# Softmax bytes transposed two to a word, widened on GpSimd, in an attention and mixture-of-experts kernel

## The chip, the core and the metric

One core of a Trainium2 chip runs the whole program in one launch. The metric is the device time in microseconds. The profile names the engines PE (TensorE matmuls), PEld (TensorE weight loads), DVE (VectorE), ACT (ScalarE), POOL (GpSimd) and SP (SyncE, which here only issues DMAs).

## What is computed

2048 tokens of width 256 go through a gated cross attention with 16 heads of 16, and then through a router and 32 experts, of which each token takes 4, plus one shared expert. Queries, keys, values and the softmax are rounded to 8-bit steps:

```python
q = _fq_sym(q, axis=-1); k = _fq_sym(k, axis=-1); v = _fq_sym(v, axis=2)
attn = jnp.einsum('bhqd,bhkd->bhqk', q, k)
attn = jax.nn.softmax(attn, axis=-1)
attn = _fq_unsigned(attn, axis=-1)          # steps of max / 255
out = jnp.einsum('bhqk,bhkd->bhqd', attn, v)
x = x + tanh(g_xattn) * (out @ Wp + bp)
logits = layernorm(x) @ router_w.T
scores = sqrt(softplus(logits)); top 4 of scores + expert_bias
x = x + tanh(g_ffn) * (sum over the 4 experts of weight * swiglu + shared swiglu)
```

## The kernel before

The tokens are 16 tiles of 128 queries. A unit is one tile and one head: 256 units, each with 128 queries against 2048 keys. Since the row maximum is subtracted first, the byte of a probability is round(exp(s - max + ln 255)), written as an 8-bit integer.

**The attention loop** runs over steps `i` from 0 to `U + LAG_V`, written out once for each engine in the same order. In step `i` TensorE computes the scores of unit `i` four times 512 keys (L559) into two alternating banks, and VectorE takes the maximum of each (L825), and every second unit the maximum over the four for two units at once (L856). GpSimd turns it into the exponent's bias, by two small instructions for two units (L762, L764). Three steps later (`LAG_X`) TensorE computes the same scores again for ScalarE, which writes exp as bytes (L635), two activations of 1024 keys a unit. The bytes go into the low byte of 16-bit words that were filled with 0x6400 beforehand (L740): read as half floats these are 1024 plus the byte. SP then issues one DMA transpose a unit, 128x2048 words into `pT` (L872). Six steps behind (`LAG_V`) TensorE multiplies the transposed blocks by the values, 16 matmuls of 16 columns (L597), and takes off the 1024 by 8 more (L600), which multiply a constant -1024 by pair sums of the values, `v_corr`. These sums are made in the setup by TensorE and VectorE (L433 to L437). The word buffer is a ring of 3, `pT` one of 4.

**Slots.** Each step has four slots between the pieces above, in which the rest of a tile's work is placed by number, `first_slot(t)` being behind the tile's last unit. Slots 2 to 33 are the output projection, the residual, the layer norm and the router's logits; the layer norm's reciprocal root is a bit trick with three Newton steps, in `helper_post`, slots 12 to 21. From slot `ROUTE` = 34 on the router follows for one tile at a time: sigmoid-like scores by a polynomial, another Newton root, top 4, ranks, and four indirect DMAs that scatter the tokens' numbers into the lists of their experts (L730). For tiles 0 to 14 the helper's small instructions run on GpSimd, for the last tile on VectorE. Every one of them waits for the one before (`InOrder.then`).

**Expert weights** come by 33 loads of 384 KB on the same SP queue, in the place of queries no longer needed, from the second tile on. Behind the attention the expert stage runs: shared expert tiles, a list of tiles per expert, gathers by indirect DMA, three matmul layers in f32, scattered rows added at the end. `dve_find_tiles` begins when the last tile is routed.

Of the kernel before, what the change touches and what calls it, by code (L numbers as in the profile page):

```python
# [17 lines left out]
P = 128  # L18
ROUND = 1.5 * 2.0 ** 23
OFFSET = 1024.0  # L20
# [14 lines left out]
def build(nc, io):  # L35
# [14 lines left out]
    with ExitStack() as ctx:  # L50
# [55 lines left out]
        v_corr = sb("v_corr", [P, NT // 2, D], F16)  # L106
        minus_offset = sb("minus_offset", [P, P], F16)
# [25 lines left out]
        ones_b = sb("ones_b", [P, 2], BF16)  # L133
        vs_hi = vT[0:2, 0, 0:D].bitcast(F16)
        vs_lo = vT[0:2, 1, 0:2 * D]

        def bank(k):
            return banks[:, k, :]
# [6 lines left out]
        consts, zeroed, zero_corr = sem("consts"), sem("zeroed"), sem("zero_corr")  # L145
# [5 lines left out]
        sum_mm, sum_s = sem("sum_mm"), sem("sum_s")  # L151
# [7 lines left out]
        def sp_setup():  # L159
            sync.dma_start(x_sb[:], io["x"].rearrange("(n p) d -> p n d", p=P)).then_inc(ld_x, 16)  # L160
            for src, dst in ((io["wq"], wq), (io["wkv"], wkv)):
# [3 lines left out]
            sync.wait_ge(zero_corr, 1)  # L165
            sync.dma_start(io["slots"].rearrange("(p n) o -> p (n o)", p=P),
                           v_corr[:].rearrange("p n d -> p (n d)").bitcast(F32)[:, 0:E * REGION // P]
                           ).then_inc(slots_clear, 16)

        def pool_setup():  # L170
# [17 lines left out]
            gpsimd.memset(v_corr[:], 0.0)  # L188
            gpsimd.memset(minus_offset[:], -OFFSET).then_inc(zero_corr, 1)
# [57 lines left out]
        def pe_setup():  # L247
# [29 lines left out]
            for n in range(ITEMS):  # L277
                if n + 2 < ITEMS:
                    pe_project(n + 2)
                if 2 <= n < 2 + NT // 4:  # L280
# [6 lines left out]
                    for m in range(4):  # L287
                        for c in range(C):
                            ins = tensor.transpose(tb[:, (2 * m + c) * P:(2 * m + c + 1) * P],
                                                   vTi[:, c, (4 * g + m) * P:(4 * g + m + 1) * P], ident_b[:])  # L290
                    ins.then_inc(v_mm4, 1)
                if 2 + NT // 4 <= n < 2 + NT // 2:
                    g = n - 2 - NT // 4
                    k = 6 + g % 2
                    if g == 0:
                        tensor.wait_ge(v_s4, NT // 4)
                    if g >= 2:
                        tensor.wait_ge(sum_s, g - 1)
                    for m in range(4):
                        ins = tensor.matmul(bank(k)[0:2, (m // 2) * D:(m // 2 + 1) * D], ones_b[:],  # L300
                                            v_int[:, 4 * g + m, :], start=(m % 2 == 0), stop=(m % 2 == 1))
                    ins.then_inc(sum_mm, 1)
# [4 lines left out]
        def act_turn_item(n):  # L307
            for m in range(2):
# [7 lines left out]
                if n == KEYS and m == 0:  # L316
                    scalar.wait_ge(zeroed, 1)
                    scalar.wait_ge(v_gone, 1)
# [47 lines left out]
        def dve_setup():  # L366
            vector.memset(q4[:], 0.0).then_inc(q4_clear, 1)
            dve.then(vector.memset(ones_b[:], 1.0))
# [17 lines left out]
            for n in range(ITEMS):  # L386
# [37 lines left out]
                if 2 + NT // 4 <= n < 2 + NT // 2:  # L424
                    g = n - 2 - NT // 4
                    sums = bank(6 + g % 2)[0:2, :]
                    if g == 0:
                        vector.wait_ge(v_round, 1)
                        vector.wait_ge(zero_corr, 1)
                        vector.wait_ge(slots_clear, 16)  # L430
                        vector.wait_ge(consts, 1)
                    vector.wait_ge(sum_mm, g + 1)
                    dve.then(vector.tensor_copy(vs_hi, sums))  # L433
                    vector.tensor_tensor(vs_lo, sums, vs_hi, ALU.subtract).then_inc(sum_s, 1)
                    vector.wait_ge(sum_s, g + 1)
                    dve.then(vector.tensor_scalar(vs_lo, vs_lo, ident[0:2, 1:2], None, ALU.mult))
                    dve.then(vector.scalar_tensor_tensor(  # L437
                        out=v_corr[0:2, 2 * g:2 * g + 2, :].rearrange("p n d -> p (n d)"), in0=vs_hi,
                        scalar=ident[0:2, 0:1], in1=vs_lo, op0=ALU.mult, op1=ALU.add))
# [852 lines left out]
```

## Time and profile before

| | us |
|---|---|
| median of 3 runs | 1303.0 (1300.68 to 1304.94) |
| profiled execution | 1300.56 |
| its span | 1299.3 |
| setup, to the first maximum | 150.7 |
| attention loop, to the last maximum | 825.8 |
| rest of the last tiles, and the experts | 322.8 |

Busy over the span: TensorE 1028.4 us (79%), VectorE 998.6 (77%), ScalarE 804.8 (62%), GpSimd 555.1 (43%). Busy shares are means over stages with different limits, so they are to be read with the waits and by stretches. A row of a group of instructions gives line, engine, operation, what is written and read, shapes, count, busy time, the mean of one, and the idle time of the engine ahead of them with what ended it.

### The profile page before, as it was taken

To read this page: it belongs to the slowest core of one execution; us is meant where nothing else is said; L and a number is where in the kernel's file an instruction comes from. 1 tells how busy PE (TensorE), PEld (TensorE's weight loads), DVE (VectorE), ACT (ScalarE), POOL (GpSimd) and SP (SyncE) were. 2 spreads that over 40 slices of the span, in tenths; PEclk is the share of its full clock that TensorE was granted. 3 is DMA by queue.
4 is the path that set the end of the run, shared out by engine and by line. 5 is a ranking of instruction groups with operands and counts; after the bars stand their busy time and mean duration, and the time that the engine had idled before them with its cause. 6 is when DMAs were issued, how large, how long until landed. Compare 5 with 4: busy or idle time off the path is not lost.

```text
span 1299.3 us, 28123 instructions
## 1 busy us (share of the span) xinstructions
PE 1028.4 (79%) x9983; PEld 614.9 (47%) x9983; DVE 998.6 (77%) x2226; ACT 804.8 (62%) x1455; POOL 555.1 (43%) x1387
## 2 busy tenths in 40 slices
PE   4978688989889888888788798877886389999700
PEld 2555344544445444444444454444444267888500
DVE  5679798989889787888788887877773677666743
ACT  0455598978778787788688787866773034555200
POOL 9163301434443353344334433434334265554476
PEclk9989699989899899999999998989896689999955
DMA  4000099999999999999999999999999035555344
GB/s 163 9 1 1 1 179 174 205 165 180 185 182 182 160 166 188 178 174 199 154 189 182 171 172 170 180 155 164 166 168 250 7 110 147 163 163 154 103 130 125
DMA packets 569085, 192.19 MB, mean 148 GB/s; under 512 B 540163, under 2 KB 558979, under 8 KB 568692
## 3 DMA queue, kind: packets, MB, share of 16 engines
q1 hardware_dynamic: 558418, 167.05, 72.2%
q0 software_dynamic: 9712, 20.95, 6.3%
q10 hardware_dynamic: 818, 2.39, 0.5%
q8 instruction: 82, 1.34, 0.4%
q14 instruction: 55, 0.45, 0.1%
HBM read 39.16 MB, written 16.96 MB: 43 GB/s over the span
## 4 chain that ended last, share of the span: by engine, by line
PE 32%; DMA 30%; DVE 18%; ACT 9%; POOL 6%; issue 5%; DVEq 0%; ACTq 0%; POOLq 0%
DMA pT<-words 26%; PE banks L559 11%; DVE hmax L825 8%; ACT words L635 7%; PE banks L988 7%; PE banks L1002 3%; DMA pT<-y_rows,y_i 3%; PE banks L597 2%; POOL pT L1226 2%; PE banks L968 2%; PE banks L534 1%; DMA x_sb<-in_x 1%; PE banks L274 1%; PE banks L600 1%; DVE root_t L376 1%
## 5 line engine op out<-in xcount | busy, mean ns | idle before, releaser
L825 DVE TENSOR_REDUCE hmax<-banks 128x1 f32<-128x512 f32 x1024 | 652.8, 682 | 97.7 <-PE banks L559 94.1
L635 ACT ACTIVATE words<-banks,nbias,sq 128x1024 uint8<-128x1024 f32 x512 | 615.2, 1205 | 173.0 <-DMA pT<-words 95.2
L559 PE MATMUL banks<-arena 128*128 128x512 bf16 x2048 | 566.6, 395 | 33.2 <-DVE hmax L825 25.0
L597 PE MATMUL banks<-arena,pT 128*128 128x16 bf16 x4096 | 231.3, 170 | 90.4 <-DMA pT<-words 89.7
L559 PEld LDWEIGHTS banks<-arena 128*128 128x128 bf16 x2048 | 166.4, 100 | 258.4 <-DVE hmax L825 167.4
L597 PEld LDWEIGHTS banks<-arena,pT 128*128 128x128 f16 x4096 | 211.0, 97 | 139.7 <-DMA pT<-words 118.6
L600 PE MATMUL banks<-v_corr,minus_offset 128*128 128x16 f16 x2048 | 202.4, 169 | 0.0
L600 PEld LDWEIGHTS banks<-v_corr,minus_offset 128*128 128x128 f16 x2048 | 167.6, 97 | 51.0 <-issue 4.7
L762 POOL TENSOR_TENSOR nb_t<-umax,neg_sq 128x2 f32<-128x2 f32 x128 | 25.1, 196 | 324.8 <-DVE umax L856 211.9
L1202 POOL DMA_INDIRECT pT<-x_norm,v_corr x95 | 93.9, 988 | 69.5 <-PE banks L968 61.7
L1043 ACT ACTIVATE words<-words 128x128 f32<-128x128 f32 x111 | 34.4, 309 | 128.9 <-DVE words L1070 128.9
L988 PE MATMUL banks<-arena,pT 128*128 x380 | 100.9, 389 | 0.0
L635 ACT ACTIVATION_READ_ACCUMULATOR words<-banks,nbias,sq 128x1 f32 x512 | 99.1, 194 | 0.0
L1070 DVE TENSOR_SCALAR words<-banks 128x256 f32<-128x256 f32 x111 | 46.9, 423 | 52.2 <-PE banks L988 50.3
L1002 PE MATMUL banks<-arena 128*128 (+1 forms) x222 | 71.1, 404 | 13.6 <-DVE arena L1083 13.2
L730 POOL DMA_INDIRECT slots<-token,pos_i x64 | 66.0, 1032 | 35.1 <-DVE pos_i L714 18.6
L1226 POOL DMA_INDIRECT pT<-y_rows,y_i x64 | 61.1, 954 | 37.6 <-DMA y_rows<-words 18.4
L988 PEld LDWEIGHTS banks<-arena,pT 128*128 128x128 f32 x380 | 66.6, 196 | 5.7
L1171 DVE SCALAR_TENSOR_TENSOR x_sb<-pT,share,x_sb 128x256 f32<-128x256 f32 x64 | 30.8, 484 | 43.0 <-DMA pT<-y_rows,y_i 42.6
L1002 PEld LDWEIGHTS banks<-arena 128*128 128x128 f32 x222 | 40.5, 196 | 28.0 <-DVE arena L1083 14.2
L1038 ACT COPY pT<-banks 128x256 f32<-128x256 f32 x95 | 35.7, 375 | 18.8 <-PE banks L968 18.8
L968 PE MATMUL banks<-ident,pT 128*128 128x128 f32 x190 | 37.9, 283 | 5.1 <-DMA pT<-x_norm,v_corr 5.1
(258 smaller groups left out, 1148.1 us busy)
## 6 DMA issues: line engine op xcount, KB each, us to landing
arena<-in_experts SPq DMA_DIRECT2D x33, 384.0 KB, 6.2
y_rows<-words SPq DMA_DIRECT2D x95, 128.0 KB
pT<-words SPq DMA_TRANSPOSE x256, 5.0
x2T<-in_ctxT ACTq DMA_DIRECT2D x1, 2048.0 KB, 9.8
x_sb<-in_x SPq DMA_DIRECT2D x1, 2048.0 KB, 14.6
x_norm<-xn SPq DMA_DIRECT2D x16, 128.0 KB, 2.5
out_y<-x_sb SPq DMA_DIRECT2D x16, 128.0 KB, 2.5
pT<-x_norm,v_corr POOLq DMA_INDIRECT x95, 3.1
```

The source lines that it names most:

```text
L559: return tensor.matmul(out, qT[:, t, h, :], kT[:, h // 2, k0:k0 + 512], start=True, stop=True)
L597: ins = tensor.matmul(bank(7)[:, cols], pT[:, v % NB, kt, :], v_int[:, kt, cols], start=(kt == 0), stop=(kt == NT - 1))
L600: tensor.matmul(bank(7)[:, cols], minus_offset[:], v_corr[:, kt // 2, cols], start=False, stop=False)
L635: scalar.activation(bytes_of[:, a % NW, half * (T // 2):(half + 1) * (T // 2), 0:1], banks[:, b0:b0 + 2, :].rearrange("p m (n o) -> p (m n ...
L730: gpsimd.indirect_dma_start(out=io["slots"], out_offset=bass.IndirectOffsetOnAxis(ap=pos_i[:, t, k:k + 1].bitcast(U32), axis=0), in_=token ...
L825: vector.tensor_reduce(hmax[:, u % MR, m:m + 1], bank(j % 2), AX.X, ALU.max).then_inc(s_max, 1)
L968: ins = tensor.transpose(bank(j % 2)[:, c * P:(c + 1) * P], xg[:, g % NX, c * P:(c + 1) * P], ident[:])
L988: ins = tensor.matmul(bank(b)[:, 0:2 * I], src[:, c, :], w, start=(c == 0), stop=(c == C - 1))
L1002: tensor.matmul(bank(6 + j % 2)[:, 0:D], hidT[:, j % R, :], w, start=True, stop=True).then_inc(t_down, 1)
L1070: vector.tensor_scalar(gu[:, q, :], bank(b)[:, 0:2 * I], 7.0, -7.0, ALU.min, ALU.max).then_inc(t_clip, 1)
L1202: gpsimd.indirect_dma_start(out=xg[:, g % NX, :], out_offset=None, in_=io["x_norm"], in_offset=bass.IndirectOffsetOnAxis(ap=rows_i[:, g:g ...
L1226: gpsimd.indirect_dma_start(out=yg[:, m % NG, :], out_offset=None, in_=io["y_rows"], in_offset=bass.IndirectOffsetOnAxis(ap=y_i[:, m:m + 1 ...
```

## The change

The bytes of two neighbouring keys now stand in one 16-bit word, so that a unit's transpose moves 128x1024 words. What comes out has the two bytes of a pair side by side; GpSimd copies them as bf16 into two separate runs of 128 per block (`pool_widen`), one step ahead of the value matmuls, which come a step later than before (`LAG_V` 7). The values are laid out in the setup so that a block holds every second key. The 1024 offset, its sums, the correction matmuls and the fill of the words go. The transposed bytes are a ring of 4, the widened `pT` one of 3.

The exponent's bias is made on VectorE, one tensor_scalar with a per-partition factor a unit, two together in every second step. The layer norm's reciprocal root is moved to VectorE for all tiles. The router runs for tiles 0 to 3, 4 to 7, 8 to 11, 12 to 14 and 15, each group behind its last tile, with the small instructions on [128, n, 32] in place of [128, 32]; the maxima for the top 4 stay one a tile, and the scatters are spread over slots, 8 apart (4 and 2 in the last two groups). The clearing of the lists takes its zeros from the query buffer.

```diff
+        NW, NP, NB, MR = 3, 4, 3, 8
+        words = room[:, 0:NW * T // 4].bitcast(U8).rearrange("p (b t) -> p b t", b=NW)
+        word_pairs = room[:, 0:NW * T // 4].bitcast(U16).rearrange("p (b t) -> p b t", b=NW)
...
-        LAG_X, LAG_V = 3, 6
+        LAG_X, LAG_C, LAG_V = 3, 6, 7
...
+        CLOSE = 34
+        GROUPS = [(t0, min(G, NT - 1 - t0)) for t0 in range(0, NT - 1, G)] + [(NT - 1, 1)]
+        GAPS = [8] * (len(GROUPS) - 2) + [4, 2]
...
-                        if half == 0:
-                            tensor.wait_ge(*turned(v))
-                            if h == 0 and t > 0:
-                                tensor.wait_ge(n_out, t)
+                        tensor.wait_ge(s_wide, v + 1)
+                        if half == 0 and h == 0 and t > 0:
+                            tensor.wait_ge(n_out, t)
                         for kt in range(half * NT // 2, (half + 1) * NT // 2):
-                            ins = tensor.matmul(bank(7)[:, cols], pT[:, v % NB, kt, :], v_int[:, kt, cols],
+                            ins = tensor.matmul(bank(7)[:, cols], pT[:, v % NB, kt // 2, kt % 2, :], v_int[:, kt, cols],
                                                 start=(kt == 0), stop=(kt == NT - 1))
-                            if kt % 2 == 0:
-                                tensor.matmul(bank(7)[:, cols], minus_offset[:], v_corr[:, kt // 2, cols],
-                                              start=False, stop=False)
...
                         scalar.activation(
-                            bytes_of[:, a % NW, half * (T // 2):(half + 1) * (T // 2), 0:1],
-                            banks[:, b0:b0 + 2, :].rearrange("p m (n o) -> p (m n) o", o=1), ACT.Exp,
+                            words[:, a % NW, half * (T // 2):(half + 1) * (T // 2)],
+                            banks[:, b0:b0 + 2, :].rearrange("p m n -> p (m n)"), ACT.Exp,
...
+        def pool_widen(u):
+            gpsimd.wait_ge(*turned(u))
+            if u >= NB:
+                gpsimd.wait_ge(s_pv, u - NB + 1)
+            gpsimd.tensor_copy(pT[:, u % NB].rearrange("p c s q -> p c q s"), bytes_T[:, u % NP]).then_inc(s_wide, 1)
...
+                if 0 <= i - LAG_C < U:
+                    pool_widen(i - LAG_C)
...
-                    gpsimd.tensor_tensor(nb_t[:, two], umax[:, two], neg_sq[:, t, h:h + 2], ALU.mult).then_inc(s_neg, 1)
-                    gpsimd.wait_ge(s_neg, u // 2 + 1)
-                    gpsimd.tensor_scalar(nbias[:, two], nb_t[:, two], LN255, None, ALU.add).then_inc(s_bias, 1)
...
+                elif s == 12:
+                    vector.wait_ge(mv_s, t + 1)
+                    dve.then(vector.tensor_scalar(v, mean_var[:, 1:2], 1e-5, None, ALU.add))
                 elif s == 14:
-                    vector.wait_ge(v_eps, t + 1)
-                    vector.tensor_scalar(r.bitcast(I32), v.bitcast(I32), 1, None, ALU.arith_shift_right).then_inc(seed1, 1)
+                    dve.then(vector.tensor_scalar(r.bitcast(I32), v.bitcast(I32), 1, None, ALU.arith_shift_right))
+                elif 15 <= s <= 21:
+                    newton(dve.then, vector, s - 15, r, v, small[:, 2:3], rstd_s)
...
+        def dve_bias(u):
+            t, h = divmod(u, H)
+            if u % 2 == 0:
+                if u >= MR:
+                    vector.wait_ge(s_exp, 2 * (u + 1 - MR) + 2)
+                vector.wait_ge(s_two, u // 2 + 1)
+            vector.tensor_scalar(nbias[:, u % MR:u % MR + 1], umax[:, u % MR:u % MR + 1], neg_sq[:, t, h:h + 1], LN255,
+                                 ALU.mult, ALU.add).then_inc(s_bias, 1)
...
+                    if half == 0 and i % 2 == 0 and 2 <= i <= U:
+                        dve_bias(i - 2)
+                        dve_bias(i - 1)
...
-                    if a >= NB:
-                        sync.wait_ge(s_pv, a - NB + 1)
-                    sync.dma_start_transpose(pT[:, a % NB, :, :], word_f16[:, a % NW, :]).then_inc(s_turn[a % NB], 16)
+                    if a >= NP:
+                        sync.wait_ge(s_wide, a - NP + 1)
+                    sync.dma_start_transpose(pairs_T[:, a % NP], word_pairs[:, a % NW]).then_inc(s_turn[a % NP], 16)
```

## Rows read from the trace of the kernel before

**Rows 1.** The page: the span, the transposes' queue, and their issues.

```profile
span 1299.3 us, 28123 instructions
...
q1 hardware_dynamic: 558418, 167.05, 72.2%
...
pT<-words SPq DMA_TRANSPOSE x256, 5.0
```

**Rows 2.** Busy time by stretches: bounds, length, engines, granted clock, DMA share, GB/s.

```profile
242.90:975.80 732.90, 626.81 (x7388) 339.37 (x7387) 612.13 (x1232) 570.49 (x939) 291.90 (x1064) 0.96 1.06 175
552.80:601.70 48.90, 43.44 (x530) 23.76 (x528) 43.57 (x90) 40.66 (x68) 20.86 (x76) 1.00 1.05 184
```

**Rows 3.** Waits from 220 to 975.8 us: us in total, times, longest.

```profile
ACT words L635 <- DMA pT<-words: 88.9, 56, 6.1
DVE hmax L825 <- PE banks L559: 86.1, 110, 5.8
PE banks L597 <- DMA pT<-words: 79.2, 51, 6.1
```

**Rows 4.** VectorE's waits in the stretch from 552.8 to 601.7 us.

```profile
DVE hmax L825 <- PE banks L559: 2.2, 5, 0.7
DVE norm L840 <- POOL norm L750: 1.1, 1, 1.1
DVE xn L787 <- POOL small L654: 1.0, 1, 1.0
```

**Rows 5.** Groups of instructions by form, whole span.

```profile
L600 PE MATMUL banks<-v_corr,minus_offset 128*128 128x16 f16 x2048 | 202.4, 169 | 0.0
...
L730 POOL DMA_INDIRECT slots<-token,pos_i x64 | 66.0, 1032 | 35.1 <-DVE pos_i L714 18.6 <-issue 8.4 <-POOL small L650 7.8
...
L762 POOL TENSOR_TENSOR nb_t<-umax,neg_sq 128x2 f32<-128x2 f32 x128 | 25.1, 196 | 324.8 <-DVE umax L856 211.9 <-ACT words L635 110.8
...
L206 POOL COPY q<-q 128x512 bf16<-128x512 bf16 x8 | 4.9, 610 | 24.5 <-DVE q L408 24.5
```

**Rows 6.** VectorE's timeline at the loop's ends and the last root: start, length, instruction.

```profile
150.70 1.29 DVE L825 TENSOR_REDUCE hmax<-banks 128x1 f32<-128x512 f32 x2 [2.01 <-PE banks L559]
...
973.35 3.10 DVE L825 TENSOR_REDUCE hmax<-banks 128x1 f32<-128x512 f32 x5
...
997.48 0.15 DVE L664 TENSOR_SCALAR small<-mean_var 128x1 f32<-128x1 f32 x1
...
1000.16 0.16 DVE L654 TENSOR_TENSOR small<-small 128x1 f32<-128x1 f32 x1
```

**Rows 7.** VectorE's timeline in the setup, 91 to 108 us.

```profile
91.75 2.66 DVE L397 TENSOR_SCALAR sk<-amax 128x32 f32<-128x32 f32 x1
...
95.55 0.43 DVE L404 TENSOR_SCALAR quant<-quant 128x512 f32<-128x512 f32 x1
...
99.64 1.43 DVE L437 SCALAR_TENSOR_TENSOR v_corr<-xn,ident 2x512 f16<-2x512 f16 x1
...
101.83 0.18 DVE L397 TENSOR_SCALAR sk<-amax 128x32 f32<-128x32 f32 x1
...
103.16 0.85 DVE L404 TENSOR_SCALAR keys<-keys 128x512 f32<-128x512 f32 x1
...
104.38 0.67 DVE L433 CAST xn<-banks 2x512 f16<-2x512 f32 x1
...
106.93 0.74 DVE L437 SCALAR_TENSOR_TENSOR v_corr<-xn,ident 2x512 f16<-2x512 f16 x1
```

**Rows 8.** GpSimd's timeline in the same stretch.

```profile
90.86 3.51 POOL L196 MEMSET arena<- 128x4096 bf16 x1
...
102.57 1.15 POOL L202 TENSOR_TENSOR quant<-kfull,q 128x512 f32<-128x512 f32 x1 [2.04 <-ACT q L359]
```

**Rows 9.** GpSimd's timeline behind the loop: router of tile 14, then the last norm.

```profile
977.44 0.25 POOL L677 TENSOR_TENSOR w<-w 128x32 f32<-128x32 f32 x1
...
988.69 0.22 POOL L750 TENSOR_TENSOR norm<-psums 128x16 f32<-128x16 f32 x1
```

More of the change, by code:

```diff
@@ L616, in act_post @@
                                 half_a.rearrange("p (c t) -> p c t", c=C)).then_inc(x2T_s, 1)
[L617 to L619 removed]
+            for g, t0, n, o in routes(slot):
+                if o == 2:
+                    scalar.wait_ge(absl_s, g + 1)
+                    scalar.activation(w2[:, 0:n], w1[:, 0:n], ACT.Exp).then_inc(exp_s, 1)
         def act_attention():
[L622 removed]
             for i in range(U + LAG_V):
@@ L717, in pool_post @@
+                alu.tensor_scalar(pos_i[:, ts], top_keys[:, ts, 0:K], -1.0, BIG, ALU.mult,
+                                  ALU.add).then_inc(pos_s if t0 + n < NT else pos_last, 1)
         def pool_post(slot):
-            for t, s in posts(slot):
-                if t < NT - 1:
-                    helper_post(pool, gpsimd, t, s)
-                if s in range(ROUTE + 43, ROUTE + 50, 2):
-                    k = (s - ROUTE - 43) // 2
-                    if k == 0:
-                        if t < NT - 1:
-                            gpsimd.wait_ge(pos_s, t + 1)
+            for g, t0, n, o in routes(slot):
+                if t0 + n < NT:
+                    helper_post(pool, gpsimd, g, t0, n, o)
+                if o >= 43 and (o - 43) % GAPS[g] == 0 and (o - 43) // GAPS[g] < K * n:
+                    m, k = divmod((o - 43) // GAPS[g], K)
+                    if o == 43:
+                        if t0 + n < NT:
+                            gpsimd.wait_ge(pos_s, g + 1)
@@ L797, in dve_post @@
+                    vector.tensor_copy(logit[:, t - GROUPS[g][0]], half_a[:, 0:E]).then_inc(logit_s, 1)
+            for g, t0, n, o in routes(slot):
+                if t0 + n == NT:
+                    helper_post(dve, vector, g, t0, n, o)
                 if o == 0:
-                    vector.wait_ge(logit_s, t + 1)
-                    vector.scalar_tensor_tensor(out=w1[:], in0=logit[:], scalar=-1.0, in1=logit[:],
+                    vector.wait_ge(logit_s, t0 + n)
+                    vector.scalar_tensor_tensor(out=w1[:, 0:n], in0=logit[:, 0:n], scalar=-1.0, in1=logit[:, 0:n],
@@ L895, in build @@
         pool_attention()
-        room = words[:].rearrange("p b t -> p (b t)").bitcast(F32)
         R, NY = 4, 3
```

281 lines of the change are left out of this document (120 added, 161 removed).

## The prediction, made before the changed kernel was built or run

> **What bounds the kernel now.** I read the page first, then the waits, then busy time by stretches of sixteen units, and last the single instructions. A unit is one head of one token tile (256 of them), a stretch is the 16 units of a tile. The page shows a span of 1299.3 us, and that the SP queue, which carries the transposes, fills 72.2% of all 16 DMA engines over the whole span; a transpose needs 5.0 us from issue to landing [rows 1]. The attention loop runs from the first row maximum at 150.7 us to the last, which ends at 976.5 [rows 6]. Inside it the DMA share is 1.06, so the DMA engines always have something pending, while VectorE is busy 612.1 of 732.9 us and GpSimd only 291.9 [rows 2]. The waits say what that does: in 756 us TensorE stood 79.2 us and ScalarE 88.9 us until a transpose landed, in 51 and 56 pieces of up to 6.4 us, and VectorE in turn 86.1 us for TensorE's scores [rows 3].
>
> From 242.9 to 975.8 us there are 223 units, 13.94 stretches, of 52.6 us each. The stretch from 552.8 to 601.7 took 48.9 us at a granted clock of 1.00, against 0.96 as the mean [rows 2]: no long transpose wait, so no TensorE pause behind which the clock fell. In it VectorE idles 4.3 us [rows 4] and works the rest. So with DMA out of the way VectorE is the bound. Its unit: five maxima in 3.10 us, the last 0.68 long, are 0.605 apart [rows 6], 2.42 a unit; the pair maximum adds some 0.25 every second unit; 2.55 on average, 40.8 a stretch. The other 3.8 us of the stretch (48.9 less 40.8 less 4.3) is per-tile work.
>
> **The change part by part.** All sums are against the profiled execution, 1300.6 us (span 1299.3 and 1.3 around it), 2.4 below the median of 1303.0.
>
> *Half the transposed words.* Each transpose moves 128x1024 two-byte words in place of 128x2048. The share of the DMA engines falls to a bit over half, so the waits of rows 3 and the clock drops behind them should go. Worth: 52.6 less 48.9 is 3.7 us a stretch, times 13.94, 51.6 us. In the undisturbed stretch VectorE still waited 2.2 us for scores [rows 4]; I give 1.3 of it to transposes, 18 us in all (0 to 30). Together -70. Next in line is VectorE, which the change also gives more work.
>
> *Correction matmuls gone.* 2048 matmuls of 16 columns leave TensorE [rows 5]. At most 202.4 us of overlapped busy time; but VectorE waits for TensorE only those 2.2 us a stretch once DMA is aside, so I take 0 beyond the item above. In the setup four groups of VectorE instructions go; one runs from 104.38 to 107.67, 3.3 us, of which some 0.6 it was held [rows 7], so 2.7 each and 11 in all; part of that was beside GpSimd's key splitting. I take -8 (-4 to -12). The fill of the word buffer, off the path, is 0. ScalarE writes the same 1024 bytes per activation, now packed: 0.
>
> *Exponent's bias on VectorE.* It adds 256 instructions of 128x1 on the bound engine. Between 0.07 (such an instruction 0.15 long, overlapped by 0.08 like the maxima) and 0.15 (not overlapped) [rows 6]; I take 0.11: +28 (18 to 38). GpSimd loses its two small ones, which were off the path.
>
> *Reciprocal root on VectorE.* Fifteen dependent instructions of 128x1 a tile. The last tile has them there now: from 997.48 to 1000.16 are 14 steps, 0.19 each [rows 6], so 2.9 us, plus 0.08 of lost overlap at each of nine places between maxima: 3.6, less the one that was there and its idle: 3.3. Fifteen tiles: +50 (43 to 54). In return the wait for GpSimd's result, 1.0 us a stretch [rows 4], goes: -14. The wait for the norm, 1.1 us, came because the router's chain stood ahead of it on GpSimd; that is now so in one tile of four: -12.
>
> *Widening on GpSimd.* 2048 elements a unit, from bytes to bf16, read in sequence, written alternately to two runs 256 bytes apart. No such instruction is in the trace. Lower bound: one-input copies of 512 elements took 0.61 us [rows 5]; a 128x2 one 0.196, so about 0.19 is fixed and an element costs 0.82 ns: 1.87 us. Upper bound: two-input instructions of 512 elements took 1.15 us [rows 8], 1.9 ns an element, so 4.0 us. I take 1.87: it too has one input. With 0.7 us a unit for the rest (four scatters a tile of 1.03 us [rows 5] and their gaps, the router, the norm) GpSimd needs 2.6 of VectorE's some 2.9. It gets through, as long as the widening stays under 2.3 us; that is the threshold of the third rival. The order on GpSimd is fixed: behind a waiting widening stand the tile's norm, the router and the scatters; behind a late one stand TensorE's value matmuls one unit on.
>
> *The shared path of VectorE and GpSimd.* In the setup a VectorE tensor_scalar of 128x32 takes 0.18 us; started inside a GpSimd memset of 3.51 us it took 2.66, until that ended; a 128x512 one took 0.85 in place of 0.43 inside a GpSimd instruction; a two-input one 1.43 in place of 0.74 [rows 7, 8]. The maxima, which read PSUM, show nothing of it. Now GpSimd is in a widening about two thirds of the time, and the fifteen root instructions of a tile, nine of them with two SBUF inputs, are new on VectorE. They stand at ten slots between maxima, two and a half units. In each, VectorE gets through one maximum (0.6) and then, at the next slot, stands for the rest of the widening, 1.1 us: 2.8 a tile, +42 for fifteen (0 to 60). Whether the 128x1 bias with one input is caught too no row shows; I take no, since the rows have only larger ones held, and it is the first rival.
> The Trainium skill, "SBUF — State Buffer", section on who interferes with whom, says the same of both kinds: a VectorE instruction with two SBUF inputs against a GpSimd one that reads SBUF, and any in a two-port mode, wait for the other's whole instruction; by that rule the change pays on every root instruction that meets a widening, and the trace agrees (2.66 against 0.18 us).
>
> *Router for four tiles at once.* The VectorE part is about even. On GpSimd the chain of 33 instructions took 11.3 us for one tile [rows 9], 0.34 each. At 128x128 a two-input one grows by 96 elements of 1.9 ns to 0.52; so some 17 us per group in place of four times 11.3. But it stands in five units, which also hold five widenings (9.8 with their gaps): 27 us against 14.5 of VectorE's. GpSimd can run ahead of TensorE by up to 3.7 us (three buffers), and other stalls cover part; I take 6 us a group for the three groups inside the loop, +18 (0 to 36).
>
> *The end.* Tiles 12 to 14 share a group that falls after the last maximum. Now the chain there is 11.3 us and already holds up the last norm [rows 9]; at 128x96 it is 15, with seven widenings (13) between: 28 in place of 14, less the transposes' 4 us no longer waited for: +10 (0 to 16). Its twelve scatters of 1.3 us hide under the last tile's own chain. The expert stage is untouched.
>
> Sum: -70 -8 +28 +50 -14 -12 +42 +18 +10 = +44, or 1345 us.
>
> **The rivals.**
> 1. *The bias is caught by the widening too.* For: every one-input SBUF instruction in rows 7 that met GpSimd was held. Against: none has one element. It comes 1.2 us into every second unit, where I expect a widening under way, and then waits up to 1.3 us. About 0.35 us a unit net of what it overlaps: +90, 1435 us.
> [...]
> 2. *Faster: the two engines hardly meet and GpSimd's lead covers the router.* If the widenings start right behind the value matmuls, and so fall beside maxima, the 42 goes, and with a lead of 3.7 us the 18 too: 1285 to 1303 us, I take 1292. For: nothing holds a PSUM maximum. Against: ten slots in a row can't all miss a widening.
> 3. *GpSimd becomes the bound.* It decides from 2.3 us per widening. At 2.9 (the middle of the bounds) a unit takes 3.7 us, the loop 947 in place of 826, with setup and end 1425; at 4.0 a unit takes 4.8 and the kernel 1700.
> The Trainium skill, "GPSIMD Engine Reference", section 7, reckons about 1.9 cycles an element for kernels there, an estimated 3.4 us for 2048 at the page's 1.2 GHz, and so would give this rival; the copies of rows 5, under one cycle an element at that clock, are against it.
> 4. *The change doesn't do what it says:* the transposes cost by the partition and not by the word, so DMA stays the bound. Then nothing is gained and the additions partly hide in DMA waits: 1350. I give it little: the queue's 558418 packets [rows 1] are 2048 a transpose and a rest, one per 256 bytes, and the bytes halve.
>
> **How the numbers follow.** Forecast 0.36, rival 1 0.22, rival 2 0.20, rival 3 0.17, rival 4 and the rest 0.05. The predicted time is the forecast's, 1345 us. Range 1285 to 1450: it takes in rival 2 but its lower edge, rival 1, and the lower half of rival 3; some 0.08 below and 0.11 above stay out. A measurement of this kernel can tell about 0.3%, 4 us. Faster by more: three quarters of rival 2 and a bit of the rest, 0.18; within: the upper end of rival 2 and the lowest sums of the forecast, 0.08; slower: 0.74.
>
> **What would show it.** DMA share of the loop near 0.6 and waits for transposes under 20 us: the first step right. Widening at 1.9 us each: GpSimd's price right; over 2.3 and the wait of TensorE for GpSimd the longest in the list: rival 3. Root instructions with a mean well over 0.16 us, many ending with a widening: the shared path. A bias mean over 0.3 us: rival 1. Maxima unit by unit at 2.7 outside root and router: VectorE the bound. The forecast falls most easily by the widening's length, and next by how the widenings lie to the root slots.

## The result and the profile after

The changed kernel takes 3022.9 us (median of four runs, 3022.2 to 3026.0) against 1304.0 for the kernel before on the same chip (1300.7 to 1310.7): 2.317 times as long, 95% interval 2.308 to 2.327. The forecast was 1345 us, with a range of 1285 to 1450.

The page of the changed kernel: its span, busy time by engine, GpSimd, granted clock and DMA share in 40 slices, the transposes' queue, the costliest groups, and the transposes' time to landing.

```profile
span 3024.7 us, 24071 instructions
...
PE 1327.6 (44%) x7908; PEld 651.3 (22%) x7908; DVE 1702.4 (56%) x2631; ACT 819.9 (27%) x1444; POOL 2680.8 (89%) x745
...
POOL 5479999999999999999999999999999999985547
PEclk9766565656566656565565656665666565557995
DMA  2011111111111111111111111111111111112544
...
q1 hardware_dynamic: 296274, 99.94, 15.3%
...
L714 POOL CAST room<-room 128x2048 bf16<-128x2048 uint8 x256 | 2336.1, 9335 | 106.6 <-PE banks L577 87.6
...
L626 DVE TENSOR_TENSOR small<-small 128x1 f32<-128x1 f32 x48 | 277.6, 5783 | 0.1
L633 DVE TENSOR_TENSOR small<-small 128x1 f32<-128x1 f32 x32 | 202.6, 6331 | 1.1
...
L760 DVE TENSOR_SCALAR xn<-x_sb,mean_var,small 128x256 f32<-128x256 f32 x16 | 126.5, 7908 | 0.0
...
room<-room SPq DMA_TRANSPOSE x256, 3.0
```

The transposes did what the diff says: 296274 packets on their queue in place of 558418 (262144 fewer, 1024 for each of the 256 transposes), landing after 3.0 us in place of 5.0 [rows 1]. But the widening (L714) takes 9.3 us, not 1.87, and GpSimd is full from end to end. Busy time by stretches, columns as in rows 2, from the loop's first maximum to its last:

```profile
152.70:2646.70 2494.00, 1001.76 (x6246) 411.86 (x6245) 1403.42 (x1795) 660.65 (x1048) 2369.25 (x458) 0.61 0.16 31
```

GpSimd works 2369 of 2494 us, where it had 292 of 733 [rows 2]. VectorE has no more work than forecast, yet the profile gives it 1403 us: being held counts as busy (with the same instructions and short widenings, in `e1_runs` below, it is 810). The clock granted to TensorE, which idles most of the time, fell from 0.96 to 0.61. The waits from 400 to 2400 us:

```profile
ACT room L612 <- PE banks L540: 1477.4, 349, 23.9
PEld banks L577 <- POOL room L714: 761.2, 133, 10.6
PE banks L577 <- POOL room L714: 668.7, 133, 9.7
...
DVE hmax L806 <- PE banks L540: 614.4, 361, 9.8
```

The DMA waits of rows 3 are gone; TensorE's value matmuls wait for the widening, and everything else for TensorE. How the hold looks, from VectorE's timeline (start, length, instruction), and under it GpSimd's in the same stretch:

```profile
1005.95 0.16 DVE L627 TENSOR_TENSOR small<-small 128x1 f32<-128x1 f32 x1
1006.15 0.69 DVE L806 TENSOR_REDUCE hmax<-banks 128x1 f32<-128x512 f32 x1
1006.75 0.14 DVE L629 TENSOR_SCALAR small<-small 128x1 f32<-128x1 f32 x1
1006.93 8.52 DVE L633 TENSOR_TENSOR small<-small 128x1 f32<-128x1 f32 x1
1015.49 0.69 DVE L806 TENSOR_REDUCE hmax<-banks 128x1 f32<-128x512 f32 x1
```

```profile
1006.86 9.20 POOL L714 CAST room<-room 128x2048 bf16<-128x2048 uint8 x1 [1.14 <-PE banks L577]
...
1019.71 9.21 POOL L714 CAST room<-room 128x2048 bf16<-128x2048 uint8 x1 [2.85 <-PE banks L577]
```

The widening begins at 1006.86; the root's multiply with two SBUF inputs, sent off 0.07 us later, takes 8.52 us in place of 0.16 and ends 0.6 us ahead of the widening, and the next maximum comes after it. TensorE gets no bank free for new scores in that time, and GpSimd afterwards waits for TensorE (2.85 us). A unit takes 2494/255 = 9.8 us, slightly more than a widening.

### The profile page after: what moved, and what is told of

It reads as the page before. It is cut to its first block and busy times, and to the rows that moved or that the text cites. A ratio compares the mean times of both kernels' runs of the same rounds, so it can differ in the third digit from the quotient of the medians.

```text
span 3024.7 us, 24071 instructions
## 1 busy us (share of the span) xinstructions
PE 1327.6 (44%) x7908; PEld 651.3 (22%) x7908; DVE 1702.4 (56%) x2631; ACT 819.9 (27%) x1444; POOL 2680.8 (89%) x745
## 3 DMA queue, kind: packets, MB, share of 16 engines
q1 hardware_dynamic: 296274, 99.94, 15.3%
## 5 line engine op out<-in xcount | busy, mean ns | idle before, releaser
L714 POOL CAST room<-room 128x2048 bf16<-128x2048 uint8 x256 | 2336.1, 9335 | 106.6 <-PE banks L577 87.6
L540 PE MATMUL banks<-arena 128*128 128x512 bf16 x2048 | 874.9, 567 | 654.2 <-DVE hmax L806 650.5
L612 ACT ACTIVATE room<-banks,nbias,sq 128x1024 uint8<-128x1024 f32 x512 | 615.8, 1203 | 1834.9 <-PE banks L540 1833.9
L577 PE MATMUL banks<-arena,room 128*128 128x16 bf16 x4096 | 199.0, 177 | 899.1 <-POOL room L714 899.1
L577 PEld LDWEIGHTS banks<-arena,room 128*128 128x128 bf16 x4096 | 196.4, 109 | 1169.2 <-POOL room L714 1020.1
L626 DVE TENSOR_TENSOR small<-small 128x1 f32<-128x1 f32 x48 | 277.6, 5783 | 0.1
L633 DVE TENSOR_TENSOR small<-small 128x1 f32<-128x1 f32 x32 | 202.6, 6331 | 1.1
L1194 POOL DMA_INDIRECT room<-x_norm,spare x95 | 93.6, 985 | 69.8 <-PE banks L960 61.6
L760 DVE TENSOR_SCALAR xn<-x_sb,mean_var,small 128x256 f32<-128x256 f32 x16 | 126.5, 7908 | 0.0
L980 PE MATMUL banks<-arena,room 128*128 x380 | 100.6, 388 | 0.0
L612 ACT ACTIVATION_READ_ACCUMULATOR room<-banks,nbias,sq 128x1 f32 x512 | 98.3, 192 | 0.0
```

The costliest lines, as they stand in the source:

```text
L540: return tensor.matmul(out, qT[:, t, h, :], kT[:, h // 2, k0:k0 + 512], start=True, stop=True)
L577: ins = tensor.matmul(bank(7)[:, cols], pT[:, v % NB, kt // 2, kt % 2, :], v_int[:, kt, cols], start=(kt == 0), stop=(kt == NT - 1))
L612: scalar.activation(words[:, a % NW, half * (T // 2):(half + 1) * (T // 2)], banks[:, b0:b0 + 2, :].rearrange("p m n -> p (m n)"), ACT.Exp ...
L626: then(alu.tensor_tensor(t1, y, y, ALU.mult))
L633: then(alu.tensor_tensor(y, y, t1, ALU.mult))
L714: gpsimd.tensor_copy(pT[:, u % NB].rearrange("p c s q -> p c q s"), bytes_T[:, u % NP]).then_inc(s_wide, 1)
```

## The experiments

**Why 9.3 us? One line of the widening, and single copies.** The theory was that the order of the writes costs, the rival that it is bytes, or 2048 elements at some fixed price. `m1_copies` measures copies alone, `e1_runs` walks the same bytes run by run in the changed kernel:

```diff
-gpsimd.tensor_copy(pT[:, u % NB].rearrange("p c s q -> p c q s"), bytes_T[:, u % NP])
+gpsimd.tensor_copy(pT[:, u % NB], bytes_T[:, u % NP].rearrange("p c q s -> p c s q"))
```

> A kernel that leaves out the whole computation: it copies x to the output and, beside that, makes single copies of 2048 elements a partition, one after another, each waited for, on GpSimd (three times round), then two on VectorE and one on ScalarE (twice round). Theory P (the widening takes 9.3 us because it writes in runs of two elements 256 bytes apart): bytes to bf16 in sequence takes 1.9 us, with the source in steps of two and the destination in sequence 1.9 us too, bf16 to bf16 with the pairs pattern takes about 9 us like the bytes with it. Theory B (GpSimd is slow in turning bytes into bf16): bytes to bf16 takes about 9 us in every pattern, bf16 to bf16 in every pattern 1.9 us. Within theory P: if the run's length counts, rows of two with a gap of two are slow and single runs with 8 or 32 byte steps are fast; if the distance of neighbouring writes counts, the 32 byte steps are slow and the rows of two with a small gap are fast.

> The changed kernel with one line different: the widening walks the same bytes and the same destination run by run (reads in steps of two bytes, writes 128 in sequence) and not pair by pair. Theory P: a widening takes 1.9 us and the kernel 1345 us as forecast for that length (1285 to 1450). Theory B: the widening stays near 9 us and the kernel near 3000 us.

GpSimd's timeline in `m1_copies` (start, length, instruction); the names say the form, pairs being the changed kernel's:

```profile
6.08 1.89 POOL L35 CAST plain_u<-byte 128x2048 bf16<-128x2048 uint8 x1
8.03 9.20 POOL L35 CAST pairs_u<-byte 128x2048 bf16<-128x2048 uint8 x1
17.29 1.89 POOL L35 CAST step2in_u<-byte 128x2048 bf16<-128x2048 uint8 x1
...
21.21 9.20 POOL L35 COPY pairs_bf<-half 128x2048 bf16<-128x2048 bf16 x1
```

Type and reading don't matter: 2048 bytes or bfloat16, read in order or at every second place, take 1.89 us. Written in pairs to two runs they take 9.20. The other engines pay too: the pairs took 5.3 us on VectorE (1.23 plain) and 9.2 on ScalarE.

`e1_runs` measured 1377.0 us (two runs), 1.052 times before (1.045 to 1.059). One line of access patterns is worth 1646 of the 1719 us. Its page has the widening at my lower bound of 1.87 us (although its fixed part had been read from a row with two inputs, L762 [rows 5]):

```profile
L714 POOL CAST room<-room 128x2048 bf16<-128x2048 uint8 x256 | 483.9, 1896 | 253.3 <-DMA room<-room 159.2
```

**Which distance is far?** `m2_steps`, after it.

> A measurement of single operations; the computation of the reference is left out, the output is the input x. First, GpSimd copies of 2048 elements (bytes to bfloat16): six whose every write lies a fixed step behind the last (step_a to step_f: 4, 8, 16, 32, 64 and 256 bytes), and four that write two runs in turn at a distance of 16, 32, 64 and 128 bytes (alt_a to alt_d); the changed kernel's is 256 bytes, 9.2 us. One that reads 128 bytes apart in turn and writes in order (read_a); and the copy run by run on VectorE (run_v) and ScalarE (run_s). Theory A, a write costs more once it leaves the small block that the one before it was in: 1.9 us up to 16 to 32 bytes, 9 us from 64 bytes on, alternating or stepping alike; read_a 1.9, run_v 1.2 to 2.2, run_s under 3. Theory B, the turning back of the address costs: all steps near 2.4 us, all alternating ones 9.2 us. Then seven VectorE instructions, each sent while a GpSimd copy of 9.2 us is under way (tensor_scalar with one pointer scalar on 1, 4 and 128 elements: hold_a to hold_c, with two on 1: hold_d, tensor_tensor of two SBUF inputs on 1: hold_e, constants on 3 and 2 elements: hold_f, hold_g). Theory A of the hold: two SBUF inputs wait for the copy's end (7 to 8.5 us), even counts of one input too, a count of 1 not (hold_a, hold_d 0.1 to 0.3 us). Theory B: only 128 elements and two inputs are held, other short ones take under 0.3 us.

```profile
4.85 2.45 POOL L38 CAST step_a<-byte 128x2048 bf16<-128x2048 uint8 x1
7.36 4.71 POOL L38 CAST step_b<-byte 128x2048 bf16<-128x2048 uint8 x1
12.13 9.23 POOL L38 CAST step_c<-byte 128x2048 bf16<-128x2048 uint8 x1
...
39.32 9.28 POOL L38 CAST step_f<-byte 128x2048 bf16<-128x2048 uint8 x1
48.67 9.25 POOL L38 CAST alt_a<-byte 128x2048 bf16<-128x2048 uint8 x1
...
76.61 9.27 POOL L38 CAST alt_d<-byte 128x2048 bf16<-128x2048 uint8 x1
85.94 1.99 POOL L38 CAST read_a<-byte 128x2048 bf16<-128x2048 uint8 x1
87.97 1.23 DVE L38 CAST run_v<-byte 128x2048 bf16<-128x2048 uint8 x1 [87.97 <-POOL read_a L38]
89.23 1.90 ACT L38 CAST run_s<-byte 128x2048 bf16<-128x2048 uint8 x1 [87.22 <-DVE run_v L38]
...
91.29 9.20 POOL L58 CAST far<-byte 128x2048 bf16<-128x2048 uint8 x1
91.49 0.95 DVE L62 RECIPROCAL wide<-src 128x128 f32<-128x128 f32 x1 [2.29 <-POOL wide L57]
92.48 0.21 DVE L65 TENSOR_SCALAR hold_a<-src 128x1 f32<-128x1 f32 x1
...
101.67 8.14 DVE L67 TENSOR_SCALAR hold_b<-src 128x4 f32<-128x4 f32 x1
...
120.49 0.27 DVE L71 TENSOR_SCALAR hold_d<-src 128x1 f32<-128x1 f32 x1
...
129.79 7.51 DVE L73 TENSOR_TENSOR hold_e<-src,two 128x1 f32<-128x1 f32 x1
...
139.09 8.14 DVE L75 TENSOR_SCALAR hold_f<-src 128x3 f32<-128x3 f32 x1
```

Theory A in kind, but the reach is shorter than I had said: a step of 4 bytes costs 2.45 us, of 8 bytes 4.71, and from 16 bytes on 8.7 to 9.3, stepping up or alternating alike. Halving with each halved step is what one would see if every newly entered block of 16 bytes cost 9.2 us / 2048 = 4.5 ns; two elements and a gap of 4 bytes by turns took 1.89 us in `m1_copies`, which this would put at 2.3, so it is a rule of thumb. Reading far apart cost 0.1 us. In the hold theory A was right in all that it named, and theory B fell: a tensor_scalar on one element, with one or two pointer scalars, was not held, and on 2, 4 and 128 elements it was (8.1 to 8.2 us). On three, an odd count, of which theory A had said nothing, it was held too. The multiply of two SBUF inputs is let go 0.6 us before the copy's end, the held tensor_scalars only at its end. But one input and many elements are not enough to be held: the reciprocal of 128x128, one input from SBUF, was sent off 0.1 to 0.2 us into each of the seven copies and took 0.95 us every time, as long as the router's reciprocal of that shape in `e4_nowiden`, which has no widenings (0.94).

**The bias, and the root, alone on the kernel before.** `b1_bias` takes the bias to VectorE, `b2_bias_root` the inverse root as well.

```diff
+vector.tensor_scalar(nbias[:, u % MR:u % MR + 1], umax[:, u % MR:u % MR + 1], neg_sq[:, t, h:h + 1], LN255,
+                     ALU.mult, ALU.add).then_inc(s_bias, 1)
-gpsimd.tensor_tensor(nb_t[:, two], umax[:, two], neg_sq[:, t, h:h + 2], ALU.mult)
-gpsimd.tensor_scalar(nbias[:, two], nb_t[:, two], LN255, None, ALU.add)
```

> The kernel before with one part of the change alone: the exponent's bias on VectorE, two instructions of 128x1 in every second step, none on GpSimd. If such an instruction isn't held by GpSimd (it was not in the changed kernel, 204 ns each with a widening under way): +28 us if VectorE is the bound throughout, down to +5 us as far as it hides in the waits for transposes. If the handling by GpSimd was on the path: a gain of up to 10 us.

> The kernel before with two parts of the change: the bias and the layer norm's reciprocal root on VectorE. Over the run with the bias alone: +36 us (15 tiles of 3.3 us, less the 1.0 us wait for GpSimd that goes), down to 0 as far as it hides in DMA waits. GpSimd's instructions are 0.2 to 0.3 us here, so being held by them can add 3 us at most.

They measured 0.991 (0.989 to 0.994) and 0.987 (0.984 to 0.991) times before. Both are faster, by about 1%, where the terms gave +28 and +50; the root's own step lies within the noise. The instructions do cost what I had said: the unit between two tiles' work, 2.42 us in every second unit before, became 2.63, so 0.105 a unit. But time came back elsewhere. The unit that holds the layer norm's apply and the store of its output took 6.5 us (mean over the tiles), then 5.6 with the bias on VectorE and 3.7 with the root too; with the bias moved, two others fell by 0.8 and 0.5. The root itself shows in the two units where it now stands, which rose by 0.7 and 1.6 us: about what the 1.9 us in the other gave back. The waits from 220 to 975 us, first of `b1_bias`, then of `b2_bias_root`, against the 88.9 of rows 3:

```profile
ACT words L635 <- DMA pT<-words: 74.8, 54, 7.1
```

```profile
ACT words L635 <- DMA pT<-words: 44.5, 45, 5.3
```

Half of ScalarE's wait for transposes went without one word less being transposed. Why is open. One path offers itself in the order of the code: SP, which issues the transposes, waits for the layer norm's output before it stores it (line 887), the transposes stand behind that, and on GpSimd the root stood behind the bias's waits. The trace of the kernel before speaks against it:

```profile
589.48 3.06 SPq L872 DMA_TRANSPOSE pT<-words  x1
...
590.24 0.41 DVE L787 TENSOR_SCALAR xn<-x_sb,mean_var,small 128x256 f32<-128x256 f32 x1 [0.97 <-POOL small L654]
...
592.59 0.57 SPq L888 DMA_DIRECT2D x_norm<-xn  x1
```

The output is ready at 590.65, and the store is issued 1.9 us later, right behind a transpose that SP was still issuing. It is so in all fifteen tiles of the loop (0.8 to 7.5 us later), so SP was not kept waiting by it.

**Undoing one part of `e1_runs`.** Router for one tile at a time; root on GpSimd; no widening:

```diff
-G = 4
+G = 1
```

```diff
+if s == 12: gpsimd.tensor_scalar(v, mean_var[:, 1:2], 1e-5, None, ALU.add)
+elif 15 <= s <= 21: newton(pool.then, gpsimd, s - 15, r, v, small[:, 2:3], rstd_s)
```

```diff
-pool_widen(i - LAG_C)
-tensor.wait_ge(s_wide, v + 1)
+tensor.wait_ge(*turned(v))
```

> The version with the widening walked run by run (1377 us by two runs), with one thing undone: the router again for one tile at a time (its group size G 1 in place of 4, so fifteen groups on GpSimd and one on VectorE). Its page reads some 18 us more for each of the tiles 5, 9 and 13, in which a group of four is computed, than for their neighbours; I had forecast 6. Theory lumps: the steps of a group of four are four times as long in the same unit and VectorE, in order, takes them ahead of its maxima; one tile at a time lies in the slack, and 30 to 54 us come back: 1323 to 1347. Rival: it is the number of small instructions held by a widening that counts; they become four times as many, and the time stays or rises, 1370 to 1410.

> The version with the widening walked run by run, with one thing undone: the layer norm's inverse root is computed on GpSimd again, 11 instructions a tile, only its shift on VectorE. Theory of the forecast, the root on VectorE costs 50 us of its own and some 42 us by being held behind widenings, less 26 us of waits gone: 60 to 70 us come back, 1307 to 1320. Rival: in the kernel before, the same move measured 0.3% faster, so the root's own instructions cost nothing; only the hold counts, 6 tensor_tensor a tile of 0.58 us mean where they take 0.2 without a widening, some 35 us in 15 tiles: 1335 to 1345. Second rival: on GpSimd the chain queues behind widenings and arrives late for the layer norm's apply on VectorE, which waits: 1370 to 1400.

> The version with the widening walked run by run, without the widening: GpSimd does not write the bfloat16 weights, and TensorE multiplies a constant buffer in their place once the transposed words have landed, so the attention's values, and all that follows from them, are not computed; every instruction but the 256 widenings and every wait but theirs stays, and the ring of transposed words has 6 places in place of 4. It measures the rest of the change: transposes halved, bias and root on VectorE, router by groups. By the forecast's terms without hold and widening (1300.6 - 70 - 8 + 28 + 50 - 26 + 18 + 10) 1303. Theory now: the bias and the root cost nothing or less (they measured -0.9 and -0.4% in the kernel before), the transposes give up to 70, and the router's groups cost what they cost without a hold: 1215 to 1270, so the widening, though it moves at 1.9 us in a unit of 3.5, costs over 100 us by holding VectorE's instructions. Rival: the widening costs nearly nothing beside the loop, and the loss is in the rest: 1340 to 1375.

Measured: `e2_router1` 1436.8 us, 1.112 (1.109 to 1.115); `e3_root` 1306.4, 1.011 (1.008 to 1.014); `e4_nowiden` 1290.4, 0.997 (0.994 to 1.000). Against the 1.052 of `e1_runs`: grouping the router does not cost but saves 6% (the lumps theory fell, and even its rival had stopped at 1410); GpSimd is busy 671 us in the loop of `e2_router1` against 581, but which part of the loss is its queue and which is held instructions was not separated. The root on VectorE costs 4 to 5% beside widenings. The whole rest, without the widening, is even with the kernel before. That is near the 1303 of the forecast's terms, but outside both ranges expected for the run (1215 to 1270 and 1340 to 1375), and in part luck: `b2_bias_root`, with all words still transposed and one tile routed at a time, had measured 0.987, less than `e4_nowiden`.

**Hold or queue?** `e5_memset` puts a GpSimd memset of nearly the same length (1.81 us), which reads nothing, in the widening's place.

```diff
-gpsimd.tensor_copy(pT[:, u % NB], bytes_T[:, u % NP].rearrange("p c q s -> p c s q"))
+gpsimd.memset(pT[:, u % NB], 1.0)
```

> The version with the widening walked run by run (1377 us), with each of the 256 widenings replaced by a GpSimd memset of the same 128x2048 buffer (1.81 us where the widening takes 1.90), under the same waits; it reads no memory. The attention's values, and all that follows from them, are not computed. It tells apart why the widening costs 87 us over the version without it (1290 us). Theory hold: a memset holds no instruction of VectorE, and the loss is VectorE's held instructions: 1285 to 1305. Rival: it is the 1.9 us of latency and GpSimd's own queue (the values product waits for it, the router's steps come between): 1350 to 1377.

It measured 1342.1 us, 1.037 (1.032 to 1.041), between the two theories, so both are at work. Tile by tile they separate. Windows from a tile's first maximum to the next one's, a tile without a router's group and one with it, in `e1_runs`; the columns are those of rows 2:

```profile
349.30:402.50 53.20, 43.62 (x392) 22.13 (x398) 50.35 (x112) 41.20 (x69) 30.82 (x19) 0.90 0.48 93
402.50:473.60 71.10, 49.97 (x397) 23.79 (x404) 57.53 (x130) 41.36 (x67) 51.86 (x65) 0.78 0.35 67
```

In quiet tiles `e5_memset` is as `e4_nowiden` (tiles 1 to 4: 3.04 to 3.07 us a unit against 3.02 to 3.08), and `e1_runs` has 3.20 to 3.33: 2.6 to 4.2 us a tile more. That is the hold of the root, as its multiplies of two SBUF inputs show, first in `e1_runs`, then in `e5_memset` (47 us less, 3 us a tile):

```profile
L633 DVE TENSOR_TENSOR small<-small 128x1 f32<-128x1 f32 x32 | 31.6, 987 | 1.1
L626 DVE TENSOR_TENSOR small<-small 128x1 f32<-128x1 f32 x48 | 27.9, 581 | 0.1
...
L626 DVE TENSOR_TENSOR small<-small 128x1 f32<-128x1 f32 x48 | 7.2, 150 | 0.1
L633 DVE TENSOR_TENSOR small<-small 128x1 f32<-128x1 f32 x32 | 5.1, 159 | 1.1
```

The 46 us by which tiles 1 to 14 of `e5_memset` exceed those of `e4_nowiden` lie elsewhere: 18 in the three tiles with a group (5, 9 and 13: 4.00, 4.05 and 3.98 us a unit against 3.54, 3.97 and 3.39) and 26 in the tiles behind them. Not all of it is GpSimd's queue, since a memset does hold some VectorE instructions: the layer norm's apply of 128x256 took 0.92 us mean (0.40 without) and a one-input step of the router of 128x128 1.79 (0.23 without), while the root's first multiply stayed at 0.15. What the queue is worth is for the next runs.

**Relieving the queue.** On `e3_root`: `e6_split` halves each widening, `e7_spread` lets the router's steps of the first three groups take two slots each (the diff shows this edit), `e8_both` does both, `e10_pace3` gives them three slots each and sets those groups' scatters 7 slots apart in place of 8.

```diff
 o = slot - first_slot(t0 + n - 1) - CLOSE
+if g < 3:
+    if o < 88 and o % 2:
+        continue
+    o = o // 2 if o < 88 else o - 44
```

> The version with the widening walked run by run and the root on GpSimd again (1306 us), with each widening in two halves of 1024 elements, and the values product waiting for its own half. A held VectorE instruction then waits for at most 0.95 us, unless the next half takes the port first. Theory: the layer norm's apply (2.3 us mean, 0.41 unheld) and the router's steps are held half as long: 10 to 25 us less, 1281 to 1296. Rival: GpSimd takes the port again between the halves before VectorE does, and each half adds some 0.06 us of start: 1303 to 1320.

> The version with the widening walked run by run and the root on GpSimd again (1306 us), with the router's steps for the first three groups of four tiles at half the pace: a step every second slot, so that 44 steps lie over 22 units in place of 11. The tiles that hold a group take 4.26 to 4.29 us a unit where quiet ones take 2.86, 23 us each, and single units in them 8.7 and 7.4. Theory: in these units GpSimd has more than a unit's work (router steps of 0.3 to 0.5 us each and a widening of 1.9), so the values product comes late and everything queues; at half the pace it fits, and 15 to 45 us come back: 1261 to 1291. Rival: what costs is each VectorE step held by a widening and each GpSimd step that holds VectorE, whose number stays: 1300 to 1315.

> Both of the last two: widening in halves, and the router's steps for groups of four at half the pace, on the version with run-by-run widening and the root on GpSimd (1306 us). If both work and don't share their gain: 1245 to 1275, and below the kernel before by 2 to 4%. If neither does: 1300 to 1325.

> The version with run-by-run widening and root on GpSimd, with the router's steps for the first three groups at a third of the pace (at half the pace it measured 1278 us, at the full pace 1306). If GpSimd's queue in the group's units is still what costs (tiles that hold one take 3.73 us a unit, quiet ones 2.86, 14 us each), another 5 to 25 us come back: 1253 to 1273. If what is left is instructions that hold or are held, whose number stays: 1274 to 1285.

Measured against before: `e6_split` 1304.4 us, 1.009 (1.006 to 1.011), nothing to tell from `e3_root`; `e7_spread` 1277.9, 0.988 (0.984 to 0.992); `e8_both` 1284.6, 0.992 (0.989 to 0.995); `e10_pace3` 1254.5, 0.971 (0.968 to 0.975), faster than both kernels. Spreading came out as its theory had it, splitting as its rival had it, and the two together gained nothing over spreading alone. The tile with the first group, in `e3_root` and then in `e10_pace3`:

```profile
376.70:445.40 68.70, 47.12 (x397) 23.22 (x404) 54.01 (x117) 41.38 (x67) 54.77 (x79) 0.85 0.35 70
```

```profile
333.70:379.60 45.90, 40.44 (x392) 21.48 (x399) 44.11 (x99) 40.97 (x68) 33.34 (x33) 1.00 0.56 107
379.60:429.90 50.30, 41.74 (x392) 21.79 (x398) 47.19 (x100) 41.00 (x67) 43.39 (x57) 0.97 0.56 95
```

It falls from 68.7 to 50.3 us, 4.4 above the quiet tile ahead of it. The number of instructions has stayed, only their pace changed. Part of the 18 us is hold even so: the apply in this tile took 4.62 us in `e3_root` and takes 1.92 here. But in `e6_split` it takes 0.43, and the tile with the first group still needs 66 us, though its halves keep GpSimd only some 2 us longer there. So what cost, for the most part, was GpSimd's queue: a unit with several router steps and a widening was longer than a unit of VectorE's. The clock comes back with it, 0.85 to 0.97.

**The bias once more**, now beside widenings: `e9_bias` is `e7_spread` with the bias on GpSimd, as in the kernel before.

> The version with run-by-run widening, root on GpSimd and the router at half pace (1278 us), with the exponent's bias on GpSimd again: two instructions a pair of units there in place of two on VectorE. In the kernel before, moving the bias to VectorE added 0.21 us to every quiet even unit (2.42 to 2.63) and yet measured 0.9% faster in all, since ScalarE's exponential no longer waited for GpSimd. Theory of the forecast's rival 1, here with a widening of 1.9 us: on GpSimd the bias queues behind the widening and the router's steps, ScalarE and with it all wait, and the time rises, 1290 to 1330. Rival: VectorE is what sets the quiet unit (2.63 and 2.69 in all versions with halved transposes), and 0.1 us a unit come back: 1250 to 1270.

It measured 1354.5 us, 1.048 (1.043 to 1.053), so 6% slower than `e7_spread`. A quiet even unit did go back to 2.42 us, but a tile's heavier units rose more (one from 3.9 to 5.7 us, another from 4.3 to 5.5), and TensorE's waits for the widening with them (from 300 to 900 us, 31.0 us in `e7_spread` and 70.2 here). GpSimd stood 58.2 us at the bias until VectorE had the pair's maximum, and the widenings stand behind that. The 1290 to 1330 expected were too low. The reason that the expectation gives for the gain in the kernel before, that the exponential had waited for GpSimd, is in no list of waits: there ScalarE waits for transposes and for TensorE alone.

## Why the prediction was wrong

**The step that failed** is "Upper bound: two-input instructions of 512 elements took 1.15 us [rows 8], 1.9 ns an element, so 4.0 us", and with it "I take 1.87". The text itself names what was special, "written alternately to two runs 256 bytes apart", and then bounds it by rows that all write in sequence. No row had that form, and an upper bound of 4.0 us was worth nothing for it: measured 9.3. The mechanism was rival 3, GpSimd as the bound from 2.3 us a widening; only its price was off. Its working, at the measured length, with 0.7 for the rest and 256 units, gives 10.0 us a unit and a loop of 2560 us, against 2494 measured (its own two examples, 3.7 and 4.8 us a unit, had added 0.8). The Trainium skill's "GPSIMD Engine Reference", section 7, which spoke for that rival with an estimated 3.4 us, was nearer than my value, but for another reason: a copy written in sequence runs at 1.89 us, little more than half its estimate, and it is the order of the writes that costs.

**Point by point,** with `e1_runs`, which has the widening that the forecast had assumed (1.90 us) and came to 1377 against 1345. Several terms erred in both directions, so the nearness of the sums is in part luck:

- *Half the transposed words, -70.* The share fell as it should, to 0.49 of the loop in place of 1.06, and the tiles clear of a group and its scatters take 45.7 to 46.0 us in `e3_root` where the kernel before took 47 to 57 from its second tile on. But no run halves the words alone, so the term's size is not shown; half of ScalarE's waits that it rests on went by the moves of bias and root alone (`b2_bias_root`).
- *Setup, -8.* Not so: the first maximum begins at 152.7 us after, at 149.9 in `e1_runs`, against 150.7 [rows 6]. Over all runs it begins at 148.3 to 154.3 us with the new setup and at 150.7 to 156.5 with the old one.
- *Bias, +28.* Price right (0.105 us a unit, I had 0.11), sum wrong: I had called GpSimd's two instructions "off the path". `b1_bias` and `e9_bias` show that they were not free. When they moved, ScalarE's waits for transposes fell from 88.9 to 74.8 us, so a part of what I had put down to the number of words was theirs.
- *Rival 1, the bias caught by the widening.* No: mean 204 ns after, 203 in `e1_runs`. The Trainium skill's "Vector Engine (DVE) Microarchitecture Reference", section 5.1, has the two-port mode also for an odd count, the same in source and destination, in the outermost dimension that is not of length one. For three elements the trace agrees (held, 8.14 us). One element has no such dimension, and it was not held (0.21 us).
- *Root +50, hold +42, its wait -14.* Together +78 beside the norm's wait; undoing it in `e1_runs` gave 71 us by the times, some 54 by the ratios. The hold alone, 2.6 to 4.2 us a tile, was forecast as 2.8. Right; it fell on the multiplies with two inputs, and the root's one-input instructions stayed at 0.14 us. Left out was the layer norm's apply, one input of 128x256, which was held too: 1.01 us in place of 0.40. In the kernel before the same edit costs nothing measurable; that it also shortens GpSimd's chain there is a likely reason, not a tested one.
- *Router by groups, +18.* A tile with a group took 71.1 us where the one ahead of it took 53.2: 18 us, not 6, for three groups 36 us more than forecast. That is about the 32 by which `e1_runs` missed (24 by the ratio), while the errors of the other terms nearly cancelled. Whatever cover "GpSimd can run ahead of TensorE by up to 3.7 us" gave, the backlog of a group was longer.
- *The end, +10.* From the start of the last maximum to the end of the span 333.9 us in `e1_runs` against 323.5: +10.4. Right.

## What to carry to other kernels

Before an element-wise copy is given to an engine, look at the order in which it writes: each element should land right behind the one before (a step of 4 bytes cost 30% on GpSimd, 8 bytes two and a half times, 16 bytes five times), and a shuffle belongs on the reading side, where the forms tried cost 0.1 us at most. An operation whose access pattern no row shows has no upper bound from rows of another pattern; measure it alone, or let the range say so. When GpSimd and VectorE share a loop, count GpSimd's work unit by unit and not as a mean, and spread its side chain over as many units as there are.

## What was not expected of the hardware

- A copy of 2048 elements takes 1.89 us on GpSimd written in sequence, 2.45 at a step of 4 bytes, 4.71 at 8 and 8.7 to 9.3 from 16 bytes on; the alternating form costs 9.2 on ScalarE (1.90 by runs) and 5.3 on VectorE (1.23).
- A VectorE tensor_scalar on one element a partition passes a GpSimd copy (0.21 us with one pointer scalar, 0.27 with two); on two, three or four elements it waits for the copy's end (8.1 us). A multiply of two SBUF inputs on one element waits until 0.6 us before it (7.5 us). A reciprocal of 128x128 with one SBUF input is not held (0.95 us).
- A GpSimd memset, which reads nothing, holds VectorE's one-input apply of 128x256 (0.92 against 0.40 us mean), but not its two-input multiplies on one element (0.15 us).
- The kernel's median on different chips differed by 1.4% before the change (1291 to 1310 us), so ratios within one comparison were used wherever less than that mattered.
